# Feed-forward weights loaded whole and quantised as three wide operands, their transposes four to a bank

### Which function is being tuned?

```python
def fp4_quant_dequant(x):
    xb = x.reshape(shape[:-1] + (shape[-1] // 16, 16))
    scale = jnp.maximum(jnp.max(jnp.abs(xb), axis=-1, keepdims=True) / 6.0, 1e-12)
    xn = xb / scale
    idx = jnp.searchsorted(_MID, jnp.abs(xn))
    return (_GRID[idx] * jnp.sign(xn) * scale).reshape(shape)

def fp4_linear(x, w):
    return jnp.einsum('bsk,nk->bsn', fp4_quant_dequant(x), fp4_quant_dequant(w))

def _L1_ffn_ref(x, w_gate, w_up, w_down):      # w_gate, w_up: 704 x 256; w_down: 256 x 704
    return fp4_linear(jax.nn.silu(fp4_linear(x, w_gate)) * fp4_linear(x, w_up), w_down)
```

### What was edited?

Each matrix gets a buffer of its own and is loaded whole, with the 128-row tiles side by side along the free axis: 6 x 256 = 1536 columns for gate and for up (the lower half of the last tile is set to zero, as 704 rows are five and a half tiles), and 2 x 704 = 1408 columns for down. The quantisation runs once per matrix on all of its columns. VectorE rounds in place; the multiplication by the scales moves to GpSimd, which writes it over the loaded weights. TensorE transposes up to four pieces into one PSUM bank, ScalarE copies a bank with one instruction (the last with two), and four banks take turns. ScalarE takes all three absolute values before the first copy, and the one buffer of absolute values is reused between matrices.

```diff
@@ -1466,13 +1466,19 @@
         xq, xn, xa, xt = sb("xq", [P, 2, D]), sb("xn", [P, 2, D]), sb("xa", [P, 2, D]), sb("xt", [P, D])
         xamax, xscale, xinv = sb("xamax", [P, D // QB]), sb("xscale", [P, 2, D // QB]), sb("xinv", [P, D // QB])
         with ExitStack() as early:
-            w_raw, w_abs, w_t = (core.sb("f1_" + n, [P, 2, FI], F32, early) for n in ("w_raw", "w_abs", "w_t"))
+            eb = lambda name, shape, dt=F32: core.sb("f1_" + name, shape, dt, early)
+            WN = FC * D
+            w_raw, w_t = eb("w_raw", [P, 3, WN]), eb("w_t", [P, 3, WN])
+            w_abs = eb("w_abs", [P, WN])
+            w_amax, w_scale, w_inv = eb("w_amax", [P, WN // QB]), eb("w_scale", [P, 3, WN // QB]), eb("w_inv", [P, WN // QB])
         hn = sb("hn", [P, 2, FI])
         ha = sb("ha", [P, 2, FI])
         silu = sb("silu", [P, 2, FI])
         act_h = sb("act_h", [P, FI])
-        loaded, o_sem, w_normed, w_abs_ready, w_quant, w_turned, w_kept, gated, stored = (
-            sem(n) for n in ("loaded", "order", "w_normed", "w_abs_ready", "w_quant", "w_turned", "w_kept", "gated", "stored"))
+        w_loaded = [sem(f"w_loaded{i}") for i in range(3)]
+        w_zero, o_sem, w_normed, w_abs_ready, w_rounded, w_quant, w_turned, w_kept, gated, stored = (
+            sem(n) for n in ("w_zero", "order", "w_normed", "w_abs_ready", "w_rounded", "w_quant", "w_turned",
+                             "w_kept", "gated", "stored"))
         hT_begun, modulated_x = sem("hT_begun"), sem("modulated_x")
         x_norm, h_ready, x_normed, x_abs, x_quant, x_turned, xT_ready, gu_summed, silu_ready = (
             tiles(n) for n in ("x_norm", "h_ready", "x_normed", "x_abs", "x_quant", "x_turned", "xT_ready", "gu_summed",
@@ -1484,21 +1490,24 @@
         gu_ps = [flat(0, GU), flat(3, GU)]
         LAST = FI - (FC - 1) * P
 
-        W = [(name, r, min(P, FI - r), D) for name in ("L1_ffn_w_gate", "L1_ffn_w_up") for r in range(0, FI, P)]
-        W += [("L1_ffn_w_down", r, P, FI) for r in range(0, D, P)]
-        W_BEFORE = [sum(-(-n // P) for *_, n in W[:i]) for i in range(len(W) + 1)]
-        W_TURNS = W_BEFORE[-1]
+        W = [("L1_ffn_w_gate", FC * D), ("L1_ffn_w_up", FC * D), ("L1_ffn_w_down", C * FI)]
+        W_LOADS = [2, 2, 1]
+        W_BANKS = 4
+        W_COPIES = [(i, k, part) for i in range(2) for k in range(C) for part in range(2)] + [(2, k, 0) for k in range(0, FC, 2)]
         by_block = lambda ap: ap.unsqueeze(2).to_broadcast([ap.shape[0], ap.shape[1], QB])
         block = ctx.enter_context(nc.Block())
 
         @block.sync
         def _(sp):
-            for i, (name, r, m, n) in enumerate(W):
-                if i >= 2:
-                    sp.wait_ge(w_normed, i - 1)
-                if i >= 1:
-                    sp.wait_ge(loaded, 16 * i)
-                sp.dma_start(w_raw[0:m, i % 2, 0:n], d[name][r:r + m, :]).then_inc(loaded, 16)
+            for i, (name, n) in enumerate(W):
+                if i < 2:
+                    full = (FC - 1) * P
+                    sp.dma_start(w_raw[:, i, 0:(FC - 1) * D].rearrange("p (t n) -> p t n", n=D),
+                                 d[name][0:full].rearrange("(t p) n -> p t n", p=P)).then_inc(w_loaded[i], 16)
+                    sp.dma_start(w_raw[0:LAST, i, (FC - 1) * D:], d[name][full:FI]).then_inc(w_loaded[i], 16)
+                else:
+                    sp.dma_start(w_raw[:, i, 0:n].rearrange("p (t n) -> p t n", n=FI),
+                                 d[name].rearrange("(t p) n -> p t n", p=P)).then_inc(w_loaded[i], 16)
             held = Held(sp, core.sem("f1_queue_turns"))
             with sp.Fori(0, B) as b:
                 with sp.Fori(0, TB) as t:
@@ -1511,28 +1520,23 @@
         def _(act):
             for s in (x_norm, x_abs, xT_ready, silu_ready, h_abs, hT_ready):
                 s.start(act)
-            def turn_back(i):
-
-                if i < 0:
-                    return
-                name, r, m, n = W[i]
-                turned = W_BEFORE[i]
-                for k in range(0, n, P):
-                    act.wait_ge(w_turned, turned + 1)
-                    kk = min(P, n - k)
-                    if n == D:
-                        at = r + (FI if name == "L1_ffn_w_up" else 0)
-                        dst = w_gu[:, k // P, at:at + m]
-                    else:
-                        dst = w_down[0:kk, k // P, r:r + m]
-                    act.activation(dst, ps[0:kk, turned % 2, 0:m], ACT.Copy).then_inc(w_kept, 1)
-                    turned += 1
-
-            for i, (name, r, m, n) in enumerate(W):
+            for i, (name, n) in enumerate(W):
                 act.wait_ge(w_normed, i + 1)
-                act.activation(w_abs[0:m, i % 2, 0:n], w_t[0:m, i % 2, 0:n], ACT.Abs, scale=MAGIC).then_inc(w_abs_ready, 1)
-                turn_back(i - 1)
-            turn_back(len(W) - 1)
+                if i >= 1:
+                    act.wait_ge(w_rounded, i)
+                act.activation(w_abs[:, 0:n], w_t[:, i, 0:n], ACT.Abs, scale=MAGIC).then_inc(w_abs_ready, 1)
+            for j, (i, k, part) in enumerate(W_COPIES):
+                act.wait_ge(w_turned, j + 1)
+                bank = ps[:, j % W_BANKS, :]
+                if i < 2:
+                    a, e = part * 4 * P, min((part + 1) * 4 * P, FI)
+                    ins = act.activation(w_gu[:, k, i * FI + a:i * FI + e], bank[:, 0:e - a], ACT.Copy)
+                elif k < FC - 2:
+                    ins = act.activation(w_down[:, k:k + 2, :], bank.rearrange("p (k n) -> p k n", k=2), ACT.Copy)
+                else:
+                    act.activation(w_down[:, k, :], bank[:, 0:D], ACT.Copy)
+                    ins = act.activation(w_down[0:LAST, k + 1, :], bank[0:LAST, D:2 * D], ACT.Copy)
+                ins.then_inc(w_kept, 1)
 
             def x_normal(b, t):
                 g = b * TB + t
@@ -1582,29 +1586,34 @@
             for s in (x_normed, x_quant, h_normed, h_rounded, x_ready):
                 s.start(dve)
 
-            def w_scale(i):
-                name, r, m, n = W[i]
-                dve.wait_ge(loaded, 16 * (i + 1))
-                fp4_scale(order, w_raw[0:m, i % 2, 0:n], amax[0:m, 0:n // QB], scale[0:m, i % 2, 0:n // QB], inv[0:m, 0:n // QB])
-                dve.tensor_tensor(blocks(w_t[0:m, i % 2, 0:n]), blocks(w_raw[0:m, i % 2, 0:n]), by_block(inv[0:m, 0:n // QB]),
+            for i in range(2):
+                dve.memset(w_raw[LAST:P, i, (FC - 1) * D:], 0.0).then_inc(w_zero, 1)
+
+            def w_scaled(i):
+                n = W[i][1]
+                if i == 0:
+                    dve.wait_ge(w_zero, 2)
+                dve.wait_ge(w_loaded[i], 16 * W_LOADS[i])
+                fp4_scale(order, w_raw[:, i, 0:n], w_amax[:, 0:n // QB], w_scale[:, i, 0:n // QB], w_inv[:, 0:n // QB])
+                dve.tensor_tensor(blocks(w_t[:, i, 0:n]), blocks(w_raw[:, i, 0:n]), by_block(w_inv[:, 0:n // QB]),
                                   ALU.mult).then_inc(w_normed, 1)
                 dve.wait_ge(w_normed, i + 1)
 
             def w_round(i):
-                name, r, m, n = W[i]
+                n = W[i][1]
                 dve.wait_ge(w_abs_ready, i + 1)
-                if i >= 2:
-                    dve.wait_ge(w_turned, W_BEFORE[i - 1])
-                fp4_round(order, w_t[0:m, i % 2, 0:n], w_abs[0:m, i % 2, 0:n], ht[0:m, 0, 0:n], hq[0:m, i % 2, 0:n],
-                          scale[0:m, i % 2, 0:n // QB], lambda ins: ins.then_inc(w_quant, 1))
-                dve.wait_ge(w_quant, i + 1)
-
-            for i in range(len(W) + 1):
-                if i < len(W):
-                    w_scale(i)
-                if i >= 1:
-                    w_round(i - 1)
-            dve.wait_ge(w_kept, W_TURNS)
+                order(dve.scalar_tensor_tensor(w_t[:, i, 0:n], w_abs[:, 0:n], SUB_ONE * MAGIC, w_t[:, i, 0:n], ALU.max, ALU.subtract))
+                dve.scalar_tensor_tensor(w_t[:, i, 0:n], w_abs[:, 0:n], SUB_ONE * MAGIC, w_t[:, i, 0:n], ALU.max, ALU.subtract
+                                         ).then_inc(w_rounded, 1)
+                dve.wait_ge(w_rounded, i + 1)
+
+            w_scaled(0)
+            w_scaled(1)
+            w_round(0)
+            w_scaled(2)
+            w_round(1)
+            w_round(2)
+            dve.wait_ge(w_kept, len(W_COPIES))
 
             def x_scale(b, t):
                 g, p = b * TB + t, t % 2
@@ -1646,6 +1655,11 @@
             held = Held(pool, core.sem("f1_pool_turns"))
             for s in (h_ready, h_quant):
                 s.start(pool)
+
+            for i, (name, n) in enumerate(W):
+                pool.wait_ge(w_rounded, i + 1)
+                pool.tensor_tensor(blocks(w_raw[:, i, 0:n]), blocks(w_t[:, i, 0:n]), by_block(w_scale[:, i, 0:n // QB]), ALU.mult
+                                   ).then_inc(w_quant, 1)
 
             def x_modulate(b, t):
                 g, p = b * TB + t, t % 2
@@ -1667,7 +1681,7 @@
             def gate_weights(b, t):
                 if t == 0:
```

(28 more changed lines are left out.)

### What did one profiled run look like?

One profiled execution on the slowest core, in us unless ns is written; L12 is line 12 of the kernel. 1 busy time (PEld: TensorE's weight loads), 2 busy tenths in 40 slices (PEclk: granted clock), 3 DMA queues, 4 the chain that ended last, 5 costly groups with the idle time before them and its releaser, 6 DMA issues. The chain is left out here.

```text
span 4524.9 us, 62919 instructions
## 1 busy us (share of the span) xinstructions
PE 4094.1 (90%) x21308; PEld 1452.5 (32%) x21308; DVE 3719.4 (82%) x4679; ACT 2948.2 (65%) x5625; POOL 541.0 (12%) x624
## 2 busy tenths in 40 slices
PE   7776568879999999999999999999999997599998
PEld 4544224512222222222223222223222222255555
DVE  7676784588888888888887888887888882899998
ACT  3443555637888876888886888886888885333333
POOL 1222333300000000000000000000000000133332
PEclk9888668979999999999999999999999999799999
DMA  3000003511111211111111121111121210000000
GB/s 113 1 0 0 0 0 133 181 44 51 55 50 54 55 52 43 54 53 53 54 50 43 53 54 53 54 53 46 49 55 50 53 48 15 23 15 15 14 14 16
DMA packets 260697, 205.65 MB, mean 45 GB/s; under 512 B 169403, under 2 KB 221377, under 8 KB 259396
## 3 DMA queue, kind: packets, MB, share of 16 engines
q1 hardware_dynamic: 260420, 202.16, 15.4%
HBM read 142.32 MB, written 59.24 MB: 45 GB/s over the span
## 5 line engine op out<-in xcount | busy, mean ns | idle before, releaser
L1241 DVE TENSOR_REDUCE a_halves<-ps 128x1 f32<-128x1024 f32 x2048 | 2414.3, 1217 | 309.0 <-PE ps L1351 305.0
L1328 ACT ACTIVATE a_prob<-ps 128x512 f32<-128x512 f32 x4096 | 2215.2, 599 | 557.6 <-PE ps L1375 557.6
L1375 PE MATMUL ps<-a_qs,a_ks 98*128 98x512 bf16 x4096 | 1262.9, 385 | 16.1 <-ACT a_prob L1328 5.9
L1393 PE MATMUL ps<-a_prob,a_vh 128*32 128x512 f32 x8192 | 1092.7, 605 | 0.7 <-ACT a_prob L1328 0.7
L1375 PEld LDWEIGHTS ps<-a_qs,a_ks 98*128 98x128 bf16 x4096 | 323.9, 97 | 1301.7 <-ACT a_prob L1328 938.0
L1351 PE MATMUL ps<-a_km,a_qm 48*128 48x512 bf16 x4096 | 666.3, 389 | 78.2 <-DVE a_halves L1241 51.6
L1708 PE MATMUL ps<-f_w_gu,f_xT 128*128 128x512 f32 (+1 forms) x768 | 334.3, 572 | 32.4 <-ACT f_xT L1553 32.4
L1351 PEld LDWEIGHTS ps<-a_km,a_qm 48*128 48x128 bf16 x4096 | 183.6, 93 | 456.1 <-issue 217.4
L1290 POOL CAST a_top_hi<-a_top 128x16 bf16<-128x16 f32 x64 | 12.7, 198 | 2509.6 <-DVE a_top L1244 2509.6
L1393 PEld LDWEIGHTS ps<-a_prob,a_vh 128*32 128x32 f32 x8192 | 161.2, 108 | 418.1 <-issue 415.6
L1572 ACT ACTIVATE f_hT<-ps 128x512 f32<-128x512 f32 x64 | 38.2, 597 | 287.4 <-PE ps L1719 287.4
(11 more groups left out here) (199 smaller groups left out, 3532.3 us busy)
## 6 DMA issues: line engine op xcount, KB each, us to landing
qk_parts<-p_parts SPq DMA_DIRECT2D x64, 384.0 KB, 2.9
a_qm<-qk_parts SPq DMA_DIRECT2D x128, 128.0 KB
a_km<-qk_parts SPq DMA_DIRECT2D x128, 128.0 KB
o_rows<-a_o_raw SPq DMA_DIRECT2D x64, 256.0 KB, 11.5
a_qs<-qk_parts SPq DMA_DIRECT2D x64, 192.0 KB
a_ks<-qk_parts SPq DMA_DIRECT2D x64, 192.0 KB
x<-in_L_attn_x SPq DMA_DIRECT2D x4, 2048.0 KB, 14.8
v_rows<-p_v SPq DMA_DIRECT2D x16, 512.0 KB, 3.8
```

The costliest lines, as they stand in the source:

```text
L1241: step_read.done(dve.tensor_reduce(halves[:, n % 2, index // 2, index % 2:index % 2 + 1], wide, AX_X, ALU.max))
L1328: units_out.done(act.activation(prob[:, g % 2, q, :], ps[:, u % S_BANKS, :], ACT.Exp, scale=0.25))
L1375: units_in.done(pe.matmul(ps[:, u % S_BANKS, :], ks[0:ROWS + 2, n % RING, t * P:(t + 1) * P], qs[0:ROWS + 2, n % RING, q * GN:(q + 1) * GN ...
L1393: ins = pe.matmul(ps[32 * q:32 * q + 32, 3, :], vh[:, n % 2, t, :], prob[:, t % 2, q, :], start=(t == 0), stop=(t == TB - 1))
```

### How long did it take before?

| | |
|---|---|
| time, median of 3 runs | 4521.84 us (4520.92 to 4523.11) |
| the profiled execution's own time | 4526.76 us |
| span of its profile | 4524.9 us |
| TensorE busy | 4094.1 us (90%) |
| VectorE busy | 3719.4 us (82%) |
| ScalarE busy | 2948.2 us (65%) |
| GpSimd busy | 541.0 us (12%) |
| 3845 to 3890 us of the span: busy TensorE, VectorE, ScalarE, GpSimd | 7.83, 38.25, 11.96, 0.00 us |
| granted TensorE clock in that stretch | 0.50 |

### What did the forecast say?

VectorE's serial chain was taken to bound the weight stage: load 5.1 us, wide operations 20.6, short ones 3.6, gaps 1.0, wait 1.4, rescaling 2.6, transposes 3.5, copies 0.9. Ending 13.5 us earlier, it gave 4508 us, range 4504 to 4512.

### Faster or slower?

The kernel needs nearly the same time, 0.26% less.

| | before | after |
|---|---|---|
| time, median of 20 runs each | 4523.45 us (4512.43 to 4528.76) | 4510.89 us (4492.47 to 4524.98) |
| the profiled execution's own time and span | 4526.76, 4524.9 us | 4513.70, 4511.9 us |
| weight stage in the trace: first load issued to last weight copy done | 52.17 us | 40.02 us |
| VectorE in the stage: instructions, busy time | 112, 43.02 us | 23, 26.76 us |

The ratio of the times is 0.9974, with a 95% interval of 0.9964 to 0.9984. That is 12.6 us less by the medians, and 7 to 16 us by the interval.

The account below looks back on a forecast made before the run.

Parts of the forecast that it names:

- nothing else runs while the weights are prepared: Weight stage, 3845.50 to 3897.67 us: the next stage waits for all prepared weights, VectorE nearly always busy; 52.2 us.
- all behind it would move up unchanged: After the weight stage: everything later starts 13.5 us earlier and otherwise stays the same.
- a VectorE instruction costs 1.04 ns a column and about 0.16 us beside it: VectorE in the weight stage: from 424 ns for 256 columns and 892 ns for 704; fewer operations save the 0.16 us.
- the first whole load lands after 5.1 us: Start of the weight stage: 704 KB load replaces one of 128 KB, so VectorE begins near 3850.6 us.
- the feared way to no gain: First wide load takes 14.8 us like the big ones; VectorE idles 9.7 us more, time ends near 4518 us.
- GpSimd's last rescaling: Weight stage, after VectorE's end at 3877.2 us: a little less than twice the 704-column price of 1387 ns, 2.6 us.
- the sum: New weight stage: first load, VectorE's work, gaps and wait, GpSimd's last rescaling, transposes and copies, ending near 3884.2 us.
- the last absolute value: Weight stage, before the last rounding: VectorE waits for ScalarE's absolute value, some 1.4 us.
- The tail of transposes and copies: End of the weight stage: twelve overlapping transposes about 3.5 us, two last copies 0.9 us.
- the forecast stage: Weight stage after the change: ends near 3884.2 us, 13.5 us earlier, against 52.2 us long before.
- The predicted gain: Whole kernel: the weight stage ends 13.5 us earlier; chance of faster by over 0.2% 0.88.

### Why was the prediction right?

The change made the kernel faster by 12.6 us (4523.45 to 4510.89 us). The main cause is the width of VectorE's instructions in the weight stage, on which the rest of the kernel waits. The stage fell from 52.17 to 40.02 us, and with narrow instructions put back and all else as changed it took 55.49 us, and the kernel 4527.18 us, 1.001 of its time before the change. Everything in the change but the width thus adds 3.3 us to the old stage's 52.17 us. The parts one by one: whole loads alone added 2.65 us to the old stage; GpSimd's rescaling adds 1.75 us over rescaling on VectorE (40.02 against 38.27 us); and packing the transposes four to a bank, with four banks in turn in place of two, saves 4.3 us in the new order (44.30 us without it), a cost that the old order mostly hid behind VectorE. The first whole load landed 4.95 to 5.35 us after its issue in these traces, so each of these differences is good to some 0.4 us; counted from VectorE's first reduction the narrow instructions cost 15.7 us, GpSimd's rescaling 1.4 us and the lack of packing 4.7 us.

The steps of the prediction, one by one:

- That nothing else runs while the weights are prepared, and that all behind it would move up unchanged, held to 1 us. From the stage's end to the end of the span the traces show 627.2 us before and 628.2 us after.
- That a VectorE instruction costs 1.04 ns a column and about 0.16 us beside it held to a few nanoseconds: 1.76 us was forecast for 1536 columns and 1759 ns measured, 1.63 us for 1408 columns and 1626 ns measured. The Trainium skill, "VectorE: DVE Perf Modes", section "The TRN2 errata — SBUF-src ops pay a fixed extra latency per instruction", gives an fp32 tensor_tensor add of N columns (N + 151) cycles at 0.96 GHz. For 256 and 1536 columns that gives an estimate of 424 and 1757 ns, and this case's tensor_tensor multiplications agree with 424 and 1759 ns. Beside that, each instruction is followed by a gap of about 0.04 us in these chains.
- That the first whole load lands after 5.1 us held: VectorE began 5.35 us after the issue. That it would take the 14.8 us of loads three times as large, the feared way to no gain, did not come about.
- That GpSimd's last rescaling takes 2.6 us held (2.58 us). What the sum left out, at nothing and without a reason, is what this engine does to its neighbour. Two VectorE instructions stood until GpSimd's ended: 1.26 in place of 0.21 us and 2.78 in place of 1.62 us, 2.2 us together. With the rescaling on VectorE both are back at 0.21 and 1.62 us.
- That VectorE would wait some 1.4 us for the last absolute value held (1.58 us).
- The tail of transposes and copies was forecast at 4.4 us and took 3.56 us, from the end of GpSimd's last operation (3880.13 us) to the end of the last copy (3883.69 us).

So the forecast stage was 38.7 us and the measured one 40.02 us. The mechanism was right, but that the sum came this close is in part luck: its one missing term, 2.2 us, was partly offset by a tail that was 0.8 us shorter than forecast, and the other terms missed by a few tenths that nearly cancel. The predicted gain of about 13.5 us stands against 12.2 us in the trace and 12.6 us by the medians. Of the 2.9 us by which 4510.89 us lies above the forecast of 4508 us, 1.6 us are the kernel before, whose median was 4521.84 us when the forecast was made and 4523.45 us over twenty runs.

The trace of the kernel before already held the sign, just behind its weight stage. A VectorE multiplication of 256 columns, 424 ns by itself, lasted 3.05 us there beside a GpSimd operation, and ended 0.27 us after it:

```profile
3901.54 2.88 POOL L1671 TENSOR_TENSOR f_w_gated<-f_w_down,mod 128x1280 f32<-128x1280 f32 x1
3901.64 3.05 DVE L1613 TENSOR_TENSOR f_xn<-f_h,f_xinv 128x256 f32<-128x256 f32 x1
```

The long instructions also fit a rule of the Trainium skill, "SBUF — State Buffer", section "Who interferes with whom": a VectorE instruction with two SBUF inputs, or one in a two-port mode such as tensor_scalar can enter, contends with a GpSimd instruction that reads SBUF, and the one issued second waits, while a tensor_reduce never contends. The trace agrees: the reduction of 1408 columns that ran beside GpSimd took 1.62 us, as it did with GpSimd idle (1.61 us), while the tensor_scalar and the scalar_tensor_tensor, which began behind GpSimd, stood.

### What carries over to other kernels?

In a set-up stage of serial small VectorE operations, count instructions first: 112 instructions, the wide ones mostly of 256 columns, were busy for 43.02 us, and the same arithmetic in 26 instructions, the wide ones of 1408 or 1536 columns, for 29.51 us. Before handing one operation of such a chain to GpSimd, compare its price there with its price on VectorE (2.80 against 1.76 us here), and look at what VectorE runs meanwhile: here a tensor_scalar and instructions with two SBUF inputs stood still until GpSimd had ended, and a tensor_reduce did not. Look in the trace at hand for such an instruction that is too long beside GpSimd before giving that engine more work. When the work is made wide, the serial ends become longer (first load, last transposes and copies), so these are to be packed in the same step: without packing the gain over the old stage would have been 7.9 instead of 12.2 us.

### What did the runs show of the hardware?

- GpSimd's multiplication costs more a column than VectorE's: 2804 ns for 1536 columns and 2585 ns for 1408, against 1758 and 1626 ns.
- A VectorE instruction that GpSimd holds up is shown as one long instruction and not as idle time, so busy time counts it as work. In the kernel with narrow instructions a TENSOR_SCALAR of 44 columns lasted 1.97 us, to 0.03 us past the end of GpSimd's operation; the same instruction took 0.19 us with GpSimd idle.
- The unchanged work ahead of the weights took between 3829 and 3846 us in the six traces. In the two shortest of them TensorE's granted clock between 300 and 400 us was 0.88 and 0.89, in the other four 0.84 or 0.85; whether the clock is the cause is not shown. This spread is larger than the effect of the change, which is why a stage is best compared in the trace and the whole over many runs.
